# Causal mask by sixteen 32x32 array tiles, and a separate stage order for each engine

## The edit

The mask of a bank becomes four products, one for each block of 32 queries, with 32 rows and 32 columns of the array each. Block `a` leaves out the keys before `32 * a`, which are never masked. The sixteen products of a sequence stand directly behind its four score products in the stage `scores`; the stage `causal` is gone from TensorE. On VectorE its part is now called `row_max`. `ORDER` becomes one list for each engine, with stages shifted by up to some slots against one another. Two stages use another shared bank.

```diff
-ORDER = [
-    ("turn_x", 2, None, 0),
-    ("scores", 0, None, None),
...
-    ("causal", 0, 0, None),
-    ("turn_x2", -4, None, None),
-    ("causal", 0, 1, None),
...
+ORDER = {
...
+    "PE": [
+        ("turn_max", -1, None, None),
+        ("turn_x", 2, None, 0),
+        ("scores", 0, None, None),
+        ("turn_x2", -4, None, None),
+        ("xscores", -5, None, None),
+        ("turn_ffn", -7, None, None),
+        ("turn_y", -3, None, None),
+        ("values", -2, None, None),
+        ("router", -7, None, None),
+        ("attn_out", -3, None, None),
+        ("gate_up", -40, None, None),
+        ("project_v", 0, None, None),
+        ("ranks", -12, None, 0),
+        ("scores_t", -1, None, None),
+        ("turn_xprobs", -5, None, None),
+        ("tall_sums", -2, None, None),
+        ("project", 2, 0, 0),
+        ("xproject", -4, None, None),
+        ("project", 2, 1, 0),
+        ("xout", -5, None, None),
+    ],
...
+    "DVE": [
+        ("row_max", 0, 2, None),
+        ("row_max", 0, 3, None),
+        ("weights", -35, None, None),
+        ("router", -7, None, None),
+        ("attn_out", -3, None, None),
...
+        ("tall_sums", -2, None, None),
...
+        ("norm_xattn", -3, None, None),
+        ("turn_x", 2, None, 0),
+        ("xout", -5, None, None),
+        ("row_max", 1, 0, None),
+        ("row_max", 1, 1, None),
+        ("xscores", -4, None, None),
+    ],
+}
...
-BANK = {"turn_xprobs": 3, ... "project": (0, 1)}
+BANK = {"turn_xprobs": 2, ... "project": (3, 1)}
...
-        causal = sb("causal", [T, HJ, T], bf16)
+        causal = sb("causal", [T, 4, T], bf16)
...
-            const(pool.affine_select(out=causal[:], in_=causal[:], compare_op=ALU.is_ge, fill=MASKED, base=0,
-                                     pattern=[[0, HJ], [-1, T]], channel_multiplier=1))
+            for j in range(4):
+                r = slice(32 * j, 32 * (j + 1))
+                const(pool.affine_select(out=causal[r], in_=causal[r], compare_op=ALU.is_ge, fill=MASKED, base=0,
+                                         pattern=[[32, 4], [-1, T]], channel_multiplier=1))
...
-                    pe.matmul(SC[j][:], qk[r, g % 2, 0, ts], k_heads[r, g % 2, :, ts], start=True, stop=False)
-
-            def causal_mask(b, j):
-                if b == 0 and j == 0:
+                    pe.matmul(SC[j][:], qk[r, g % 2, 0, ts], k_heads[r, g % 2, :, ts], start=True, stop=True)
+                if b == 0:
                     pe.wait_ge(const_ready, CONSTS)
-                pe.matmul(SC[j][:], ident16[:], causal[:].rearrange("p a t -> p (a t)"), start=False, stop=True).then_inc(scored, 1)
+                for j in range(NJ):
+                    r = slice(32 * j, 32 * (j + 1))
+                    for a in range(4):
+                        keys = T - 32 * a
+                        mm = pe.matmul(SC[j][32 * a:32 * (a + 1), :].rearrange("p (i t) -> p i t", i=HJ)[:, :, 32 * a:], ident16[r, r],
+                                       causal[r, a, 32 * a:].rearrange("p (i t) -> p i t", i=1).broadcast_to([32, HJ, keys]),
+                                       start=False, stop=True, skip_group_check=True)
+                    mm.then_inc(scored, 1)
```

More of the change, by code:

```diff
@@ L52 @@
 XL = 8
-ORDER = [
-    ("turn_x", 2, None, 0),
-    ("scores", 0, None, None),
-    ("weights", -35, None, None),
-    ("scatter", -13, 1, None),
-    ("causal", 0, 0, None),
-    ("turn_x2", -4, None, None),
-    ("causal", 0, 1, None),
[L65 to L98, removed]
@@ new lines @@
+ORDER = {
+    "SP": [
+        ("project", 2, 0, 0),
+        ("project", 2, 1, 0),
+        ("turn_max", 1, None, None),
+        ("turn_x2", -3, None, None),
+    ],
+    "POOL": [
+        ("exps", -2, 2, None),
+        ("exps", -2, 3, None),
+        ("scatter", -14, 0, None),
+        ("scatter", -14, 1, None),
+        ("norm_x", 3, None, 0),
+        ("weights", -34, None, None),
+        ("exps", -1, 0, None),
+        ("attn_out", -4, None, None),
+        ("exps", -1, 1, None),
+    ],
[16 more added lines that the diff above has]
+        ("tall_sums", -2, None, None),
+        ("project", 2, 0, 0),
+        ("xproject", -4, None, None),
+        ("project", 2, 1, 0),
+        ("xout", -5, None, None),
+    ],
+    "ACT": [
+        ("turn_xprobs", -6, None, None),
+        ("exps", -2, 2, None),
+        ("split", -37, None, None),
+        ("exps", -2, 3, None),
+        ("rstd_xattn", -4, None, None),
+        ("turn_max", -1, None, None),
+        ("rstd_x", 3, None, 0),
+        ("xproject", -5, None, None),
+        ("turn_x", 2, None, 0),
+        ("weights", -35, None, None),
+        ("turn_x2", -4, None, None),
+        ("turn_ffn", -7, None, None),
+        ("turn_y", -3, None, None),
+        ("rstd_ffn", -6, None, None),
+        ("xscores", -5, None, None),
+        ("values", -2, None, None),
+        ("project_v", 0, None, None),
+        ("exps", -1, 0, None),
+        ("exps", -1, 1, None),
+        ("route", -11, None, 0),
+    ],
+    "DVE": [
+        ("row_max", 0, 2, None),
+        ("row_max", 0, 3, None),
+        ("weights", -35, None, None),
+        ("router", -7, None, None),
+        ("attn_out", -3, None, None),
+        ("ranks", -12, None, 0),
+        ("norm_x_stats", 4, None, 0),
+        ("turn_xprobs", -5, None, None),
+        ("norm_ffn", -6, None, None),
+        ("route", -11, None, 0),
+        ("tall_sums", -2, None, None),
+        ("project", 2, 0, 0),
+        ("project", 2, 1, 0),
+        ("split", -37, None, None),
+        ("norm_xattn", -3, None, None),
+        ("turn_x", 2, None, 0),
+        ("xout", -5, None, None),
+        ("row_max", 1, 0, None),
+        ("row_max", 1, 1, None),
+        ("xscores", -4, None, None),
+    ],
+}
@@ L99 @@
 LATE = {"weights": NJ, "split": 2, "gate_up": 1}
 GROUP_STAGES = ("norm_x_stats", "rstd_x", "norm_x", "turn_x", "project", "route", "ranks")
[L101 to L112, removed]
+ENTRIES = [entry for entries in ORDER.values() for entry in entries]
@@ L116, with timeline @@
+FIRST_SLOT = -max(ahead for _, ahead, _, _ in ENTRIES)
+END_SLOT = B - min(ahead for name, ahead, _, _ in ENTRIES if name not in LATE)
+def timeline(engine):
+    for s in range(FIRST_SLOT, END_SLOT):
+        for name, ahead, part, which in ORDER[engine]:
+            b = s + ahead
+            if 0 <= b < LATE.get(name, B) and (which is None or b % GB == which):
+                yield (name, b // GB if name in GROUP_STAGES else b) + (() if part is None else (part,))
 SHARED = 4
 ROUTE_CONSTS = 4 + 2 * E + 4
-CONSTS = 8
+CONSTS = 11
@@ L121 @@
 W_LOADS = 15
-BANK = {"turn_xprobs": 3, "turn_x": 1, "turn_y": 2, "xproject": 0, "attn_out": 2, "values": 0, "xscores": 1, "turn_ffn": 3, "xout": 3, "turn_max": 2, "project_v": 1, "tall_sums": 1, "router": 3, "turn_x2": 0, "ranks": 0, "project": (0, 1)}
+BANK = {"turn_xprobs": 2, "turn_x": 1, "turn_y": 2, "xproject": 0, "attn_out": 2, "values": 0, "xscores": 1, "turn_ffn": 3, "xout": 3, "turn_max": 2, "project_v": 1, "tall_sums": 1, "router": 3, "turn_x2": 0, "ranks": 0, "project": (3, 1)}
 SETUP_FILLS = (1, 1, 1, 1)
@@ L128, in bank_fills @@
     count, fill = list(SETUP_FILLS), {}
-    for item in [x for s in range(FIRST_SLOT, END_SLOT) for x in timeline(s)]:
+    for item in timeline("PE"):
         name = item[0]
@@ L364, in scores_free, with run @@
                     self.ge(maxed if name == "scores" else exped, NJ * (b + 1))
[L366 to L371, removed]
+            def run(self, engine, stages):
+                for name, *args in timeline(engine):
+                    stages[name](*args)
         def put_bank(item):
@@ L421, in turn_max @@
                              max_rows[:].bitcast(fp32)).then_inc(max_placed, 16)
-            w.run(dict(turn_x2=turn_x2, project=project, turn_max=turn_max))
+            w.run("SP", dict(turn_x2=turn_x2, project=project, turn_max=turn_max))
             w.bank_read(("values", B - 1))
@@ L553, in weights @@
                     pool.iota(padrow_i[:, :, C + 1], pattern=[[T, E + SPARE]], base=TRASH, channel_multiplier=1).then_inc(pad_ready, 1)
-            w.run({"norm_x": norm_x, "exps": exps,
+            w.run("POOL", {"norm_x": norm_x, "exps": exps,
                    "attn_out": attn_out, "scatter": scatter, "weights": weights})
@@ L762, in down @@
                 mm.then_inc(down_done, 1)
-            w.run(dict(turn_x=turn_x, project=project, project_v=project_v, scores=scores, causal=causal_mask, turn_max=turn_max, scores_t=scores_t,
+            w.run("PE", dict(turn_x=turn_x, project=project, project_v=project_v, scores=scores, turn_max=turn_max, scores_t=scores_t,
                        values=values, tall_sums=tall_sums, turn_y=turn_y, attn_out=attn_out, turn_x2=turn_x2,
@@ L949, in weights @@
                     act.activation(wgu_hi[:, e, :], wgu_raw[e // 4][:, e % 4, :], ACT.Copy).then_inc(wgu_hi_done, 1)
```

(4 more changed lines are left out.)

## What the kernel has to compute

```python
x = x + attn(layernorm(x))          # below
x = x + xattn(ctx, layernorm(x))    # one head of 128
x = x + ffn(layernorm(x))           # 8 experts, 2 per token, and a shared one

def attn(x, ...):
    q, k, v = (to_heads(t) for t in split(x @ W_attn.T + b_attn, 3))
    att = einsum('bhqd,bhkd->bhqk', q * f, k * f) * HD ** -0.5
    att = where(tril(ones((T, T))), att, finfo.min)
    y = einsum('bhqk,bhkd->bhqd', softmax(att), v)
    return merge(y) @ W_proj.T + b_proj
```

## Baseline

| | |
|---|---|
| median of 3 runs | 524.39 us (523.89 to 524.8) |
| profiled execution, and its span | 523.54 us, 521.5 us |
| TensorE (PE) busy | 443.0 us (85%), 3612 instructions |
| VectorE (DVE) busy | 381.4 us (73%) |
| GpSimd (POOL) busy | 273.2 us (52%) |
| ScalarE (ACT) busy | 271.6 us (52%) |
| mask products, L632 | 128 of 386 ns each, 42.8 us busy |
| row maxima, L1082 | 128 of 680 ns each, 81.3 us busy |
| exponentials, L880 | 128 of 607 ns each, 69.6 us busy |

### Profiler output for the unedited kernel

How to read it: one execution, slowest core, us unless ns; L and a number is a source line. 1 busy time by engine, 2 the same in 40 slices (tenths; PEclk the granted TensorE clock), 3 DMA queues, 4 the chain that set the end, 5 groups by cost and what they waited for, 6 DMA issues and landing times. The chain is left out here.

```text
span 521.5 us, 11896 instructions
## 1 busy us (share of the span) xinstructions
PE 443.0 (85%) x3612; PEld 304.7 (58%) x3612; DVE 381.4 (73%) x1236; ACT 271.6 (52%) x887; POOL 273.2 (52%) x368
## 2 busy tenths in 40 slices
PE   2658889998998898998998978659898989989993
PEld 2323455555555555554655555437687878878783
DVE  5653667879979789789789676967576666666685
ACT  1014476775676766666666656552254545545520
POOL 6214262453564855846755655566165555556571
PEclk9978999999999999999999988567899999999998
DMA  7510101001002011010111002512122322323294
GB/s 199 134 42 2 48 8 47 16 10 48 18 23 69 18 46 47 23 63 23 34 58 34 18 29 88 158 42 84 47 79 78 88 80 79 86 77 88 66 335 123
DMA packets 41596, 34.57 MB, mean 66 GB/s; under 512 B 6464, under 2 KB 36432, under 8 KB 41536
## 3 DMA queue, kind: packets, MB, share of 16 engines
q1 hardware_dynamic: 36478, 24.51, 16.5%
q0 software_dynamic: 4320, 8.99, 5.2%
q10 hardware_dynamic: 738, 0.33, 0.2%
HBM read 17.26 MB, written 12.09 MB: 56 GB/s over the span
## 5 line engine op out<-in xcount | busy, mean ns | idle before, releaser
L560 POOL DMA_INDIRECT ys<-ctx_t,xload x71 | 68.6, 966 | 60.5 <-ACT ctx_t L974 58.1
L541 POOL TENSOR_SCALAR_AFFINE_SELECT probs<-probs 128x512 f32<-128x512 f32 x128 | 78.6, 651 | 35.6 <-ACT probs L880 35.6
L1082 DVE TENSOR_REDUCE negmax<-ps_scores 128x4 f32<-128x512 f32 x128 | 81.3, 680 | 16.8 <-PE ps_scores L632 16.1
L880 ACT ACTIVATE probs<-ps_scores 128x512 f32<-128x512 f32 x128 | 69.6, 607 | 33.1 <-PE ps_scores L651 33.1
L534 POOL DMA_INDIRECT xs<-xrow,posu x64 | 63.5, 993 | 22.7 <-issue 14.6
L791 PE MATMUL ps_scores<-wide,xe 128*128 x213 | 68.8, 432 | 0.0
L547 POOL TENSOR_TENSOR x1b<-x,bias 128x128 f32<-128x128 f32 x32 | 14.6, 456 | 77.4 <-DVE x L1103 77.4
L1287 DVE COPY probs<-ps_shared 128x256 f32<-128x256 f32 x71 | 30.1, 425 | 24.9 <-PE ps_shared L799 24.5
L808 PE MATMUL ps_shared<-wd,probs 128*128 x284 | 43.8, 277 | 0.1
L964 ACT ACTIVATE xe<-ps_scores 128x128 fp32r<-128x128 f32 x71 | 19.7, 278 | 44.7 <-PE ps_scores L783 44.7
L632 PE MATMUL ps_scores<-causal,ident 128*128 128x512 bf16 x128 | 42.8, 386 | 0.0
(11 more groups left out here) (215 smaller groups left out, 1040.3 us busy)
## 6 DMA issues: line engine op xcount, KB each, us to landing
xload<-xs SPq DMA_DIRECT2D x71, 66.0 KB, 1.9
wide<-qk SPq DMA_DIRECT2D x64, 64.0 KB, 1.9
wide<-ys SPq DMA_DIRECT2D x8, 512.0 KB, 7.3
ctx_t<-in_ctx SPq DMA_DIRECT2D x32, 64.0 KB, 2.0
out_x<-res SPq DMA_DIRECT2D x8, 256.0 KB, 3.1
ys<-ctx_t,xload POOLq DMA_INDIRECT x71, 2.2
wd<-in_L_ffn_w_down SPq DMA_DIRECT2D x8, 128.0 KB, 3.3
xs<-xrow,posu POOLq DMA_INDIRECT x64, 2.3
```

The costliest lines, as they stand in the source:

```text
L541: pool.affine_select(out=part, in_=part, compare_op=ALU.is_ge, fill=0.0, base=0, pattern=[[0, HJ], [1, T]], channel_multiplier=-1).then_in ...
L560: pool.indirect_dma_start(out=ys, out_offset=bass.IndirectOffsetOnAxis(ap=xload_i[:, i % XL, C + 1:C + 2], axis=0), in_=ybuf[:, i % 4, :], ...
L880: act.activation(probs[:, b % 2, j * HJ:(j + 1) * HJ, :].rearrange("p a t -> p (a t)"), SC[j][:], ACT.Exp)\
L1082: dve.reduce_max(negmax[:, b % 2, j * HJ:(j + 1) * HJ], SC[j][:].rearrange("p (i t) -> p i t", i=HJ), axis=AX.X, negate=True).then_inc(max ...
```

## On the chip

The edit saved 1.5% of the run time.

The changed kernel takes 515.49 us (median of four runs, 515.07 to 518.74) beside 524.14 us of the kernel before on the same chip: a ratio of 0.9854, with a 95% interval of 0.9806 to 0.9902. It is about 1.5% faster, where 3.3% was forecast. The ratios in this document are those on record and not quotients of the two medians, from which they differ by up to 0.3 per cent. The profiled execution took 515.11 us, its span 513.4 us.

What follows compares the result with a forecast made beforehand. The prediction took TensorE and VectorE to share the limit, with VectorE's 7.8 us leaving room below the 9.2 us slot. It summed 524 - 12 (mask) - 5 (orders) = 507 us, with 8 chances in 10 for 494 to 521 us.

Steps and rivals of the forecast that it cites:

- The sum 12 + 5: Whole kernel: 12 us saved by the mask and about 5 us by shorter waits, taken from 524 to give 507 us.
- TensorE and VectorE share the limit: Steady pipeline, 150 to 200 us: TensorE busy 45.61 of 50 us, VectorE 42.53, or 7.8 us of a 9.2 us slot.
- A shorter mask gives TensorE 0.37 us a sequence: Mask products on TensorE: four wide ones at 0.88 us replaced by sixteen small ones at 0.5 us, gaining about 0.37 us.
- Twelve us over 32 sequences, if the slot follows it: Pipeline slots: TensorE's mask gain of about 0.37 us a sequence shortens the kernel by 12 us if slots follow.
- Five us for the new orders: Stage orders: earlier maxima on VectorE and an unspread mask on TensorE shorten waits by 0.15 us a slot, about 5 us.
- The slower case: New orders: a stage ahead of a ready one costs 0.3 us more in 32 slots, near 529 us; slower 0.15.
- The pipeline's end: End of the pipeline: the gate product moves behind the last router product, worth little either way.

## Review

### Why the prediction was wrong

The forecast was 507 us, 17 us less than before; the kernel took 515.5 us, half of that gain. The direction and the wide range held.

The main cause of the measured outcome: once in four slots VectorE does the routing, and there it, and not TensorE, sets the time. What the two parts of the change save on TensorE therefore does not add up, and each part alone finds nearly all of what both find together. The tiles in the old single list, standing together behind the scores, took the kernel from 524.2 to 518.3 us (ratio 0.9859, interval 0.9797 to 0.9921). The new lists with the old wide mask took it from 525.2 to 516.3 us (0.9816, 0.9738 to 0.9895). Both together took it from 524.1 to 515.5 us (0.9854, 0.9806 to 0.9902), no more than either. So on top of the new lists the tiles made no difference that the runs can tell: TensorE stood out the saved time, and waited 7.2 us in 200 for VectorE's normalised tile instead of 0.9. That it is VectorE's work was shown by leaving about 1.1 us of its routing steps out of the changed kernel, with all of TensorE's work kept: it took 510.8 us, and in the last group of four slots the slot of the routing went from 9.55 to 8.37 us while TensorE's wait of 1.13 us there vanished.

A group of four slots of the pipeline shows the same sum: 36.47 us before, 35.50 with the tiles alone, 35.35 with the lists alone, 35.48 with both. The gains do not stand in the same slots. The tiles alone took 0.32 to 0.33 us from each of the three other slots and nothing from the slot of the routing; the lists alone took 0.81 us from the slot of the routing, 0.26 and 0.14 us from the two behind it, and nothing from the first. With both, the three other slots are 0.26 to 0.38 us shorter than before, and the slot of the routing is as long as before.

**The sum 12 + 5.** This is the step that failed. The forecast added 12 us for the mask and 5 us for the orders as if TensorE's time were the last to end in every slot. On the new lists the first term came to nothing that the medians show, 516.3 to 515.5 us.

**TensorE and VectorE share the limit.** Right for the average, and wrong as it was used. The forecast divided VectorE's busy time evenly, 7.8 us of a slot of 9.2, and took the rest as room in each slot. VectorE's work is uneven: the routing comes once in four slots. These are the rows of VectorE's timeline in the changed kernel, from 187 to 214 us, at which it waited for another engine (start, busy us, engine, line, and the wait in brackets):

```profile
187.29 0.75 DVE L1113 SCALAR_TENSOR_TENSOR qk<-ps_shared,bqk,ropes 128x512 f32<-128x512 f32 x1 [0.28 <-PE ps_shared L652]
188.59 0.75 DVE L1113 SCALAR_TENSOR_TENSOR qk<-ps_shared,bqk,ropes 128x512 f32<-128x512 f32 x1 [0.55 <-PE ps_shared L652]
...
213.74 0.26 DVE L1135 RECIPROCAL ysum<-ps_shared 128x16 f32<-128x16 f32 x1 [0.77 <-PE ps_shared L715]
```

From 188.59 to 213.74 - 0.77 = 212.97 us it waited for nobody, 24.4 us of a group of 35.5. A faster TensorE cannot shorten that stretch.

**A shorter mask gives TensorE 0.37 us a sequence.** The mechanism was right, and the size was low: the sixteen small products take 0.35 us where the forecast had 0.5 and the four wide ones took 0.88, so the gain is 0.53. With the right size the forecast would have been some 5 us further off; that this error pulled it towards the measured time was luck.

**Twelve us over 32 sequences, if the slot follows it.** This condition failed. On top of the new lists two slots of a group became 0.41 and 0.24 us shorter by the tiles, the third none, and the slot of the routing took 0.78 us back: TensorE came to the transpose of VectorE's normalised tile sooner and waited 1.57 us for it, where with the wide mask it waited 0.17. VectorE also lost time there itself. Its counting steps fell together with GpSimd's selects and took 2.21 us for 1.46. The Trainium skill's page "SBUF — State Buffer", section Who interferes with whom, says that a VectorE instruction with two SBUF inputs contends with a GpSimd instruction that reads SBUF; the lengthening of these steps agrees, but no run moved the one away from the other. It is at most a part of the cause: the whole routing stage took only 0.37 us longer, and in another group, where it was 0.09 us shorter than with the wide mask, TensorE still waited 0.98 us. In two other groups VectorE waited 1.04 and 0.41 us for a transfer of GpSimd's scatter. The one steady group of the changed kernel with no such wait and no longer routing stage took 34.90 us, 0.45 less than with the wide mask; so a part of the tiles' gain may be there to be had on the new lists too, which no run separates.

**Five us for the new orders.** Too low for what they do alone, 525.2 - 516.3 = 8.9 us, and too high for what they add to the tiles, 518.3 - 515.5 = 2.8 us, which is inside the intervals. The forecast's reason, that VectorE can begin its maxima sooner, is small: VectorE waited 1.9 us in 200 for the scores before, under 0.1 us a slot, and for none now. One move that does pay is on TensorE, the products of the next cross-attention projection ahead of the output product, in the time in which that one waits for ScalarE's copy. With this move undone the changed kernel took 520.3 us (0.9915, 0.9883 to 0.9947), the wait was 13.0 us in 200 instead of 5.2 (11.8 before), and one slot of four was 0.39 us longer. That accounts for the slot behind the routing. It does not account for the 0.81 us that the lists alone take from the slot of the routing; there TensorE's waits fell from 0.74, 0.57 and 0.66 us to 0.17 and 0.32, and which of the other moves did that stays open.

**The slower case.** It was laid to a bad place in a list, 529 us. The lists were not bad, but a bad place exists: with the same tiles left at the three places of the old mask stages, the kernel took 531.0 us, slower than before (1.0112, 1.0041 to 1.0183).

**The pipeline's end.** It was called worth little. From the last score products to the end of the span it became 3.6 us shorter (223.1 to 219.5). In the other traces this stretch took 219.9 to 221.8 us, and 221.1 and 221.2 with the tiles in the old list, so not all of it is the work of the moves; what did it stays open.

### What to carry to other kernels

Before two gains are added, ask whether the same engine ends last in every slot: run each alone, and read the slots one by one, not their mean, since a stage that comes once in four slots can keep another engine full there. In the single list of this kernel the small array tiles paid when all of them stood together; spread among full-array products they cost more than the wide product that they replaced. Where an in-order engine waits for another's copy, moving one ready stage ahead of the waiting one can be worth as much as shortening the work.

### What the runs showed of the hardware

Sixteen products on 32x32 tiles, of up to 512 columns, went through in 0.35 us, eight in 0.33 and four in 0.31: nearly the price of one set, whichever of these numbers of tiles it had. A product on the whole array ahead of such a set took 0.09 to 0.10 us longer than among its like (0.20 for 0.11, and 0.32 for 0.22). Four wide products in a row took 0.87 us at the same granted clock of 1.00, in the new lists with the wide mask.
